# Cross attention and FFN block: engine orders changed, and a tile's four bias matmuls placed together behind its eight full ones

## The chip, the cores and the metric

One core of a Trainium2 chip. The metric is the device time of one execution in microseconds; the profile's span, from the first to the last instruction, is a little shorter. The kernel is written by hand: each engine has its own instruction stream, and semaphores join them.

## The reference

The input `x` is 1024 tokens of 256 values. Each token belongs to one of four experts by its id; the experts' weights are the four 256x256 matrices of `ctx`, which serve as gate, up and down weights alike. Behind it stands a feed forward part with ternary weights and activations rounded to 8 bits.

```python
h = layernorm(x)
e = min(clip(ids) // 3125, 3)
x = x + (silu(h @ ctx[e].T) * (h @ ctx[e].T)) @ ctx[e]
h = layernorm(x)
q(h) = clip(round(h * s), -128, 127) / s, s = 127 / max|h| of the row
w(W) = clip(round(W / g), -1, 1) * g, g = mean|W|
hid = silu(q(h) @ w(gate).T + gate_b) * (q(h) @ w(val).T + val_b)
out = x + q(hid) @ w(out).T + out_b
```

## The kernel before

Tokens are sorted by expert into 8 tiles of 128 rows. VectorE and TensorE work out the places from the ids, and GpSimd then gathers the rows of `x` tile by tile with indirect DMAs (`gather(t)`, L320, semaphore `x_in[t]`). The constants that this needs, `consts_sb`, come in one DMA of 1040 bytes a partition, with the triangle, the ones and the counting row in their last 768.

Attention runs in pairs of tiles. `stats1(b)` and `norm1_even(b)` (VectorE) and `norm1_odd(b)` (ScalarE) normalise, `make_rstd(b)` (GpSimd, L334) gives the reciprocal root. TensorE transposes (`transpose_h`, L865), multiplies (`product`, L877 and L885), ScalarE and VectorE make silu times value (`silu`, `make_gu`), TensorE transposes (`transpose_g`, L896) and multiplies again (`project`, L909 and L915), and VectorE adds (`add_y`). Tiles that hold a boundary between experts have extra entries, 3 and 4. Entry 5 is the last pair. While TensorE waits for the first rows it runs `warm` matmuls (L855), whose result nothing reads: one behind each of eleven register loads, and six more.

For each of the three weights, ScalarE sums the absolute values (`sum_weights(i, c)`, L466), TensorE adds over the partitions (`total_weights`), VectorE makes the thresholds (`make_gamma`), and then the weight is made ternary: ScalarE compares with one threshold (`find_side`, L472) and VectorE with the other (`quantise`, L591). Half of the output weight is instead made ternary by GpSimd alone (`quantise_out`, three instructions for each of two quarters, L386 to L391). It stands in GpSimd's order behind `split_bias` and ahead of `make_rstd2(0)`.

The feed forward part goes tile by tile, j = 0 to 7. `gate_value(j, c)` (L955, L959) computes 512 of the 1024 hidden values, c = 0 and 1, of gate and of value: four full matmuls, and then two bias matmuls of 32 rows which add the bias at exact precision. Bank 2+2c holds the gate half and bank 3+2c the value half. ScalarE makes `gate_act` (L544) from the gate bank and VectorE `make_hid` (L788) from both. VectorE finds the row's largest value and its scale (L798, L813, L803), GpSimd rounds the tile (L423), TensorE transposes it (`transpose_hidden`, L968), ScalarE copies it to SBUF (`hid_t`, L551), TensorE multiplies it by the output weight (`output`, L980), VectorE finishes (`finish`, L794), and GpSimd scatters the rows (L327). Each engine's order is as written in the code. TensorE's is

```python
for j in range(LAST):
    gate_value(j + 2, 0)
    transpose_hidden(j)
    gate_value(j + 2, 1)
    output(j)
```

with `transpose_q` for the pairs 2 and 3 inside j = 1 and 2. ScalarE's is, for each tile j, `gate_act` of half 0, the copy `hid_t` of tile j - 2, `gate_act` of half 1. `output(j)` for j over 0 waits for `finish(j - 1)`, since there is one output bank. Tile 7 is rounded in halves, by VectorE and GpSimd.

SP issues the DMAs of the weights: gate at once, value behind `x_in[1]` with the biases, output behind `x_in[3]`.

Of the kernel before, what the change touches and what calls it, by code (L numbers as in the profile page):

```python
# [15 lines left out]
P = 128  # L16
# [31 lines left out]
UPPER = TOK + TILES  # L48
ONES = UPPER + P // 2
IOTA = ONES + P // 2  # L50
TABLE = IOTA + P // 2


def build(nc, x, ids, consts, eyes, ctx_t, gate_t, val_t, out_t, gate_b, val_b, out_b, out):
    with ExitStack() as stack:
# [8 lines left out]
        consts_sb = sb("consts_sb", [P, TABLE], F32)  # L64
        eyes_sb = sb("eyes_sb", [P, 2 * P], F32)
        upper = consts_sb[:, UPPER:ONES].bitcast(F16)
        ones16 = consts_sb[:, ONES:IOTA].bitcast(F16)
        iota16 = consts_sb[:, IOTA:TABLE].bitcast(F16)
        any16 = consts_sb[:, UPPER:TABLE].bitcast(F16)
# [106 lines left out]
        o_ps = bank[6][:, 0:D]  # L176

        ids_in = sem("ids_in")
        consts_in = sem("consts_in")
        eyes_in = sem("eyes_in")  # L180
# [35 lines left out]
        w_out_made = sem("w_out_made")  # L216
# [59 lines left out]
        def _(sp):  # L276
# [30 lines left out]
        def _(pool):  # L307
# [75 lines left out]
            def quantise_out(c):  # L383
                part = slice(c * 512, (c + 1) * 512)
                pool.wait_ge(gamma_made, 9)
                pool.tensor_scalar(side[:, 2, part], w_sb[:, 2, part], half[:, 2:3], None,  # L386
                                   ALU.is_gt).then_inc(w_out_made, 1)
                pool.tensor_scalar(w_q[:, 2, part], w_sb[:, 2, part], neg_half[:, 2:3], None,  # L388
                                   ALU.is_lt).then_inc(w_out_made, 1)
                pool.wait_ge(w_out_made, 3 * c + 2)  # L390
                pool.tensor_tensor(w_q[:, 2, part], w_q[:, 2, part], side[:, 2, part],  # L391
                                   ALU.subtract).then_inc(w_out_made, 1)
# [14 lines left out]
            quantise_out(0)  # L407
            quantise_out(1)
# [11 lines left out]
            for j in range(TILES):  # L420
                pool.wait_ge(scale_h_made, j + 1)
                if j < LAST:
                    pool.tensor_scalar(hid[:, j % 2, :], hid[:, j % 2, :], scale_h[:, j:j + 1], LIFT,  # L423
                                       ALU.mult, ALU.add).then_inc(hid_rounded, 1)
                else:
                    pool.tensor_scalar(hid[:, 1, 512:HIDDEN], hid[:, 1, 512:HIDDEN], scale_h[:, LAST:TILES], LIFT,
                                       ALU.mult, ALU.add).then_inc(last_rounded[1], 1)
                if j == 1:
                    coefficients(2)
                    coefficients(3)  # L430
                if j < 6:
                    make_x1b(2 + j)
                if j >= 2:
                    scatter(j - 2)
# [4 lines left out]
        def _(act):  # L439
            nc.scalar.preload_act_table(ACT.Silu)  # L440
# [126 lines left out]
        def _(dve):  # L567
# [20 lines left out]
            def quantise(i, c):  # L588
                part = slice(c * 512, (c + 1) * 512)
                dve.wait_ge(side_made, 2 * i + c // 2 + 1 if i < 2 else 5)  # L590
# [27 lines left out]
                              ALU.is_equal).then_inc(route, 1)  # L618
            for j in range(TILES):
# [128 lines left out]
            norm1_even(1)  # L748
            make_gu(0)
            make_gamma(1)  # L750
            stats1(2)
            quantise(1, 0)
            norm1_even(2)
            stats1(3)
            make_gu(1)
            norm1_even(3)
# [14 lines left out]
            norm2_even(0)  # L771
            make_gu(5)
            find_scale(0)
# [3 lines left out]
            add_y(5)  # L777
            quantise(2, 2)
            quantise(2, 3)
            stats2_(2)  # L780
# [10 lines left out]
            def finish(j):  # L791
                dve.wait_ge(o_done, j + 1)
                dve.wait_ge(x1b_made, j + 1)
                dve.scalar_tensor_tensor(result[:, j, :], o_ps, deq_out[:, j:j + 1], x1b[:, j, :],  # L794
# [12 lines left out]
            for j in range(LAST):  # L807
# [14 lines left out]
                if j >= 2:  # L822
# [21 lines left out]
            finish(LAST - 1)  # L844
            dve.wait_ge(last_hidt_done, 2)
            dve.tensor_scalar(hid_t[:, 1, KH // 2:KH, :], last_hidt_ps[1], unlift[:, :], None,
                              ALU.add).then_inc(last_hidt_made[1], 1)
            finish(LAST)

        @block.tensor  # L850
        def _(pe):
            def warm(count):

                for _ in range(count):
                    pe.matmul(p_ps[0][:, 0:3 * P], ones16, any16, start=True, stop=True)  # L855
# [89 lines left out]
            def gate_value(j, c):  # L945
# [25 lines left out]
            def output(j):  # L971
                if j == 0:
                    pe.wait_ge(w_out_made, 6)
                    pe.wait_ge(w_q_made, 10)
                    pe.wait_ge(y_added, ADDED[-1])
                else:
                    pe.wait_ge(result_made, j)
                pe.wait_ge(hidt_made, j + 1)
                for k in range(KH):
                    last = pe.matmul(o_ps, hid_t[:, j % 2, k, :], w_out[:, k, :],  # L980
# [4 lines left out]
            pe.wait_ge(consts_in, 16)  # L985
# [22 lines left out]
            edge = []  # L1008
            for i in range(E - 1):
                edge.append(pe.value_load(edge_tile[0:1, i:i + 1], min_val=0, max_val=TILES - 1))  # L1010
                warm(1)
# [102 lines left out]
```

## Time and profile before

| | |
|---|---|
| median of 3 runs | 113.1 us (111.08 to 114.25) |
| the profiled execution, its own time | 111.83 us |
| its span | 110.0 us |
| mean granted TensorE clock | 0.933 |
| busy: TensorE, VectorE, ScalarE, GpSimd | 73.0, 68.6, 51.2, 54.3 us |

Busy times are sums over one execution; a busy TensorE counts matmuls that overlap in its pipeline. A timeline row gives the start, the time from the first start to the last end of the instructions merged in it, the engine and line, and their count.

### The profile page before, as it was taken

The page shows a single profiled execution, that of the slowest core. Times are in us where ns is not written, and L with a number is a line of the kernel's source. Part 1 is how long each engine was busy: PE and PEld are TensorE (multiplying, and loading weights), DVE is VectorE, ACT ScalarE, POOL GpSimd, SP SyncE. Part 2 cuts the span into 40 slices and gives each one's busy share as a digit, 9 for nine tenths or more (in the row PEclk, how much of TensorE's full clock was granted, in tenths as well). Part 3 has the DMA queues.
Part 4 walks back from the last instruction along what each step waited for, and adds up shares of the span by engine and source line. Part 5 has one row for each costly group of instructions (what it writes and reads, how often), then busy time and mean ns, then how long its engine had stood idle before and what let it go on. Part 6 is the DMA issues. An engine that isn't in the chain of part 4 may idle for free.

```text
span 110.0 us, 1446 instructions
## 1 busy us (share of the span) xinstructions
PE 73.0 (66%) x414; PEld 44.1 (40%) x414; DVE 68.6 (62%) x202; ACT 51.2 (47%) x80; POOL 54.3 (49%) x93
## 2 busy tenths in 40 slices
PE   0253779669499999600329582959599999994530
PEld 0132114547369988400217231214256545443420
DVE  0385777124795668601643875999986799799510
ACT  4045620594869614000373316268785873675200
POOL 7007668700420008999155045334885757953750
PEclk9999999999999999997555898599999999999997
DMA  2896469971000000100000000000001010111021
GB/s 34 240 365 262 101 165 306 226 311 46 0 0 6 0 0 1 6 1 0 0 3 0 0 6 3 0 0 0 0 3 48 0 54 0 48 48 48 21 75 48
DMA packets 3455, 6.81 MB, mean 62 GB/s; under 512 B 1528, under 2 KB 1912, under 8 KB 3448
## 3 DMA queue, kind: packets, MB, share of 16 engines
q1 hardware_dynamic: 2680, 4.63, 13.4%
q0 software_dynamic: 768, 2.10, 6.6%
q8 instruction: 3, 0.05, 0.2%
q14 instruction: 4, 0.03, 0.1%
HBM read 5.65 MB, written 1.05 MB: 61 GB/s over the span
## 4 chain that ended last, share of the span: by engine, by line
PE 34%; DVE 24%; ACT 12%; POOL 10%; issue 9%; DMA 5%; SPq 1%; POOLq 1%; ACTq 0%; DVEq 0%
PE bank L909 7%; PE bank L855 7%; PE bank L955 6%; DVE hid L788 6%; DMA w_sb<-gate_t 5%; DVE hid_max L798 5%; ACT w_abs L466 3%; POOL w_q L388 3%; POOL side L386 3%; PE bank L980 3%; PE bank L885 2%; POOL w_q L391 2%; PE bank L959 2%; ACT side L472 2%; PE bank L865 2%
## 5 line engine op out<-in xcount | busy, mean ns | idle before, releaser
L955 PE MATMUL bank<-w_q,qt 128*128 128x512 bf16 x64 | 17.8, 403 | 5.8 <-DVE hid L788 4.7
L544 ACT ACTIVATE gate_act<-bank,deq 128x512 f32<-128x512 f32 x16 | 10.9, 691 | 11.4 <-PE bank L959 11.2
L788 DVE SCALAR_TENSOR_TENSOR hid<-bank,deq,gate_act 128x512 f32<-128x512 f32 x16 | 11.7, 746 | 4.3 <-ACT gate_act L544 4.3
L334 POOL TENSOR_TENSOR rstd<-var_eps,minus_half 128x2 f32<-128x2 f32 x8 | 6.6, 833 | 14.6 <-DVE var_eps L675 14.5
L423 POOL TENSOR_SCALAR hid<-hid,scale_h 128x1024 f32<-128x1024 f32 x7 | 8.0, 1147 | 11.1 <-DVE scale_h L803 11.1
L320 POOL DMA_INDIRECT x_sb<-x,token_at x8 | 8.0, 998 | 8.0 <-DVE token_at L626 6.1
L909 PE MATMUL bank<-ctx_sb,gt 128*128 x32 | 9.5, 450 | 3.6 <-ACT gt L460 3.6
L478 ACT ACTIVATE h<-x_sb,shift,rstd 128x256 f32<-128x256 f32 x8 | 4.6, 592 | 12.8 <-DVE shift L679 12.8
L955 PEld LDWEIGHTS bank<-w_q,qt 128*128 128x128 bf16 x64 | 5.8, 101 | 11.9 <-DVE hid L788 5.4
L798 DVE TENSOR_REDUCE hid_max<-hid 128x1 f32<-128x1024 f32 (+1 forms) x8 | 9.2, 1154 | 0.3
L327 POOL DMA_INDIRECT out<-result,token_at x8 | 8.1, 1007 | 2.7 <-DVE result L794 1.7
L980 PE MATMUL bank<-w_q,hid_t 128*128 128x256 bf16 x56 | 7.3, 273 | 2.9 <-DVE result L794 2.5
L909 PEld LDWEIGHTS bank<-ctx_sb,gt 128*128 128x128 f32 x32 | 6.9, 225 | 5.4 <-issue 2.4
L896 PE MATMUL bank<-eyes_sb,gu 128*128 128x128 f32 x16 | 3.1, 322 | 8.9 <-DVE gu L687 8.9
L855 PE MATMUL bank<-consts_sb 128*128 128x384 f16 x17 | 7.4, 509 | 2.1 <-issue 2.1
L466 ACT ACTIVATE w_abs<-w_sb 128x1024 bf16<-128x1024 f32 x6 | 6.3, 1052 | 5.1 <-DMA w_sb<-gate_t 4.8
L877 PE MATMUL bank<-ctx_sb,ht 128*128 x32 | 7.8, 386 | 0.9 <-ACT ht L444 0.9
L687 DVE TENSOR_TENSOR gu<-gu,bank 128x512 f32<-128x512 f32 (+1 forms) x6 | 3.9, 642 | 7.1 <-ACT gu L454 7.1
L551 ACT ACTIVATE hid_t<-bank,unlift 128x1024 bf16<-128x1024 f16 x7 | 7.8, 1108 | 0.9 <-PE bank L968 0.9
L472 ACT ACTIVATE side<-w_sb,half 128x1024 bf16<-128x1024 f32 x5 | 5.5, 1142 | 5.6 <-DVE inv_gamma L586 5.6
L679 DVE SCALAR_TENSOR_TENSOR shift<-mean_var,rstd 128x2 f32<-128x2 f32 x8 | 2.1, 264 | 9.3 <-POOL rstd L334 7.5
L591 DVE SCALAR_TENSOR_TENSOR w_q<-w_sb,neg_half,side 128x512 bf16<-128x512 f32 x10 | 7.3, 745 | 0.4 <-ACT side L472 0.4
(118 smaller groups left out, 146.5 us busy)
## 6 DMA issues: line engine op xcount, KB each, us to landing
w_sb<-gate_t SPq DMA_DIRECT2D x2, 512.0 KB, 5.6
ctx_sb<-ctx_t SPq DMA_DIRECT2D x2, 512.0 KB, 7.6
w_sb<-val_t SPq DMA_DIRECT2D x2, 512.0 KB, 4.8
w_sb<-out_t SPq DMA_DIRECT2D x2, 512.0 KB, 8.9
consts_sb<-table SPq DMA_DIRECT2D x1, 130.0 KB, 2.9
eyes_sb<-eyes SPq DMA_DIRECT2D x1, 128.0 KB, 5.9
x_sb<-x,token_at POOLq DMA_INDIRECT x8, 5.5
out_b_sb<-out_b SPq DMA_DIRECT2D x1, 128.0 KB, 7.5
```

The lines of the kernel that those rows point to most:

```text
L320: pool.indirect_dma_start(out=x_sb[:, t, :], out_offset=None, in_=x[:, :], in_offset=bass.IndirectOffsetOnAxis(ap=token_at[:, t:t + 1], ax ...
L327: pool.indirect_dma_start(out=out[:, :], out_offset=bass.IndirectOffsetOnAxis(ap=token_at[:, t:t + 1], axis=0), in_=result[:, t, :], in_of ...
L423: pool.tensor_scalar(hid[:, j % 2, :], hid[:, j % 2, :], scale_h[:, j:j + 1], LIFT, ALU.mult, ALU.add).then_inc(hid_rounded, 1)
L466: act.activation(w_abs[:, :], w_sb[:, i, c * 1024:(c + 1) * 1024], ACT.Abs, accum_out=w_sum[:, i, c:c + 1]).then_inc(abs_summed[i], 1)
L544: act.activation(gate_act[:, j % 2, c * 512:(c + 1) * 512], gv_ps[2 * c], ACT.Silu, scale=deq[:, j, 0:1]).then_inc(gate_made, 1)
L551: act.activation(hid_t[:, m % 2, :, :], hidt_ps[m % 2], ACT.Identity, bias=unlift[:, :]).then_inc(hidt_made, 1)
L788: dve.scalar_tensor_tensor(hid[:, j % 2, part], gv_ps[2 * c + 1], deq[:, j, 1:2], gate_act[:, j % 2, part], ALU.mult, ALU.mult).then_inc(h ...
L798: dve.tensor_reduce(to, hid[:, j % 2, part], AXIS_X, ALU.max, apply_absolute_value=True).then_inc(done, 1)
L855: pe.matmul(p_ps[0][:, 0:3 * P], ones16, any16, start=True, stop=True)
L909: last = pe.matmul(y_ps[m % 2][:, s, :], gt[:, of % 2, (fb * 2 + s) * P:(fb * 2 + s + 1) * P], ctx_sb[:, expert[2 * of + s], fb, :], start ...
L955: pe.matmul(gv_ps[2 * c + i], qt[:, j, k, :], gate_val[i][:, k, c * 512:(c + 1) * 512], start=(k == 0), stop=False)
L980: last = pe.matmul(o_ps, hid_t[:, j % 2, k, :], w_out[:, k, :], start=(k == 0), stop=(k == KH - 1))
```

## The change

Each engine's order changes, some of the work changes engine, and the bias matmuls are regrouped:

- `quantise_out` is gone. ScalarE does `find_side(2, 0)` and VectorE `quantise(2, 0)` and `quantise(2, 1)` as for the other weights. The semaphore `w_out_made` is gone.
- `gate_value(j, 0)` issues its four full matmuls only. `gate_value(j, 1)` issues its four, then the bias matmuls of both halves, and raises `gv_done` by two behind the last.
- The constants are split: `consts_sb` without the last 768 bytes a partition, and a new `pairs_sb`, issued from ScalarE's queue.
- SP issues the value weights without a wait, the biases behind `x_in[3]`, the output weights behind `x_in[5]`. GpSimd issues five gathers ahead of its first `make_rstd`.
- 4 warm matmuls instead of 17. Other orders on TensorE, ScalarE and VectorE, as in the diff.
- `output(6)` has a bank of its own, and so does not wait for `finish(5)`. The second half of tile 7 is rounded by ScalarE.

```diff
             load_weights(0, 0)
...
-            sp.wait_ge(x_in[1], 16)
             load_weights(1, 0)
             load_weights(1, 1)
+            sp.wait_ge(x_in[3], 16)
             sp.dma_start(bias_sb[0:P // 2, :], gate_b).then_inc(bias_in, 16)
             sp.dma_start(bias_sb[P // 2:P, :], val_b).then_inc(bias_in, 16)
             sp.dma_start(out_b_sb[:, :], out_b.partition_broadcast(P)).then_inc(out_b_in, 16)
-            sp.wait_ge(x_in[3], 16)
+            sp.wait_ge(x_in[5], 16)
             load_weights(2, 0)
             load_weights(2, 1)
...
             pool.wait_ge(token_made, 1)
-            for t in range(4):
+            for t in range(5):
                 gather(t)
             make_rstd(0, var_eps, rstd, var_ready, rstd_made)
-            gather(4)
             gather(5)
...
             split_bias()
-            quantise_out(0)
-            quantise_out(1)
...
             for j in range(TILES):
-                pool.wait_ge(scale_h_made, j + 1)
                 if j < LAST:
+                    pool.wait_ge(scale_h_made, j + 1)
...
-                else:
-                    pool.tensor_scalar(hid[:, 1, 512:HIDDEN], hid[:, 1, 512:HIDDEN], scale_h[:, LAST:TILES], LIFT,
-                                       ALU.mult, ALU.add).then_inc(last_rounded[1], 1)
...
         def _(act):
+            act.dma_start(pairs_sb[:, :], pairs16).then_inc(pairs_in, 16)
...
             find_side(0, 1)
+            sum_weights(1, 0)
+            sum_weights(1, 1)
             norm1_odd(0)
             copy_ht(0)
-            sum_weights(1, 0)
-            sum_weights(1, 1)
+            find_side(1, 0)
             norm1_odd(1)
             silu(0)
             copy_ht(1)
-            find_side(1, 0)
             find_side(1, 1)
-            copy_gt(0)
             norm1_odd(2)
             silu(1)
+            copy_gt(0)
             copy_ht(2)
             norm1_odd(3)
+            sum_weights(2, 0)
             copy_gt(1)
             copy_ht(3)
-            sum_weights(2, 0)
+            sum_weights(2, 1)
             silu(2)
-            sum_weights(2, 1)
             silu(3)
-            copy_gt(2)
             silu(4)
+            find_side(2, 0)
             find_side(2, 1)
             act.wait_ge(made, 9)
+            copy_gt(2)
+            silu(5)
             norm2_odd(0)
-            silu(5)
             round_h2(0)
             round_h2(1)
             norm2_odd(1)
             copy_gt(3)
+            copy_qt(0)
             round_h2(2)
             round_h2(3)
-            copy_qt(0)
             copy_qt(1)
...
+            act.wait_ge(scale_h_made, TILES)
+            act.activation(hid[:, 1, 512:HIDDEN], hid[:, 1, 512:HIDDEN], ACT.Identity, scale=scale_h[:, LAST:TILES],
+                           bias=lift[:, :]).then_inc(last_rounded[1], 1)
...
+            quantise(0, 1)
             stats1(0)
-            quantise(0, 1)
+            quantise(0, 2)
             norm1_even(0)
-            quantise(0, 2)
             stats1(1)
+            make_gamma(1)
+            norm1_even(1)
             quantise(0, 3)
+            stats1(2)
+            make_gu(0)
+            norm1_even(2)
+            quantise(1, 0)
+            stats1(3)
+            make_gu(1)
+            norm1_even(3)
+            quantise(1, 1)
...
             add_y(0)
-            quantise(1, 1)
             quantise(1, 2)
+            quantise(1, 3)
             make_gu(2)
+            scale_bias()
+            make_gamma(2)
             make_gu(3)
-            quantise(1, 3)
             make_gu(4)
             add_y(1)
-            scale_bias()
-            make_gamma(2)
+            quantise(2, 0)
+            quantise(2, 1)
             add_y(2)
             add_y(3)
             stats2_(0)
             stats2_(1)
             norm2_even(0)
+            find_scale(0)
             make_gu(5)
-            find_scale(0)
             norm2_even(1)
             find_scale(1)
             add_y(4)
-            add_y(5)
             quantise(2, 2)
             quantise(2, 3)
+            add_y(5)
...
             finish(LAST - 2)
-            finish(LAST - 1)
             dve.wait_ge(last_hidt_done, 2)
...
+            finish(LAST - 1)
             finish(LAST)
...
                         pe.matmul(gv_ps[2 * c + i], qt[:, j, k, :], gate_val[i][:, k, c * 512:(c + 1) * 512],
                                   start=(k == 0), stop=False)
-                for i in range(2):
-                    rows = slice(32 * (CH * i + c), 32 * (CH * i + c + 1))
-                    last = pe.matmul(gv_ps[2 * c + i], coef_t[rows, j, :], bias_rows[rows, :],
-                                     start=False, stop=True)
-                last.then_inc(gv_done, 1)
+                if c == 0:
+                    return
+                for c in range(CH):
+                    for i in range(2):
+                        rows = slice(32 * (CH * i + c), 32 * (CH * i + c + 1))
+                        last = pe.matmul(gv_ps[2 * c + i], coef_t[rows, j, :], bias_rows[rows, :],
+                                         start=False, stop=True)
+                last.then_inc(gv_done, CH)
...
-            expert = []
-            for t in range(TILES):
-                expert.append(pe.value_load(expert_of[0:1, t:t + 1], min_val=0, max_val=E - 1))
-                warm(1)
...
-            pe.wait_ge(var_ready, 1)
-            warm(6)
+            warm(4)
             pe.wait_ge(eyes_in, 16)
+            total_weights(1)
             transpose_h(0)
...
             product(0)
             transpose_h(1)
+            product(1)
             transpose_g(0)
-            total_weights(1)
-            product(1)
+            transpose_h(2)
             project(0)
-            transpose_h(2)
             transpose_g(1)
             transpose_h(3)
             product(2)
             product(3)
+            transpose_g(2)
             product(4)
             total_weights(2)
-            transpose_g(2)
             project(1)
...
             transpose_g(5)
+            transpose_q(0)
             project(5)
-            transpose_q(0)
             gate_value(0, 0)
```

## Rows read from the trace of the kernel before

**Rows 1.** The page's slices: granted TensorE clock in tenths, 40 slices of 2.75 us.

```profile
PEclk9999999999999999997555898599999999999997
```

**Rows 2.** The chain of waits, middle of the span (start, us, what).

```profile
42.56 1.55 POOL side L386
...
51.23 0.69 POOL rstd L334
```

**Rows 3.** Timeline of VectorE (start, us, engine, line, operation, count).

```profile
44.65 0.17 DVE L675 TENSOR_SCALAR var_eps<-mean_var 128x2 f32<-128x2 f32 x1
...
54.83 0.17 DVE L707 RECIPROCAL scale_x<-step_x 128x2 f32<-128x2 f32 x1
...
67.28 1.41 DVE L788 SCALAR_TENSOR_TENSOR hid<-bank,deq,gate_act 128x512 f32<-128x512 f32 x2 [1.89 <-ACT gate_act L544]
```

**Rows 4.** The page's groups by line: busy us, mean ns of one, idle before.

```profile
L788 DVE SCALAR_TENSOR_TENSOR hid<-bank,deq,gate_act 128x512 f32<-128x512 f32 x16 | 11.7, 746 | 4.3 <-ACT gate_act L544 4.3
...
L472 ACT ACTIVATE side<-w_sb,half 128x1024 bf16<-128x1024 f32 x5 | 5.5, 1142 | 5.6 <-DVE inv_gamma L586 5.6
...
L591 DVE SCALAR_TENSOR_TENSOR w_q<-w_sb,neg_half,side 128x512 bf16<-128x512 f32 x10 | 7.3, 745 | 0.4 <-ACT side L472 0.4
```

**Rows 5.** Timeline of TensorE: two `project` of a pair.

```profile
44.02 1.89 PE L909 MATMUL bank<-ctx_sb,gt 128*128 x8
...
57.24 3.75 PE L909 MATMUL bank<-ctx_sb,gt 128*128 x8 [2.07 <-ACT gt L460]
```

**Rows 6.** Windows: stretch, length, busy us of each engine, clock, DMA share, GB/s.

```profile
20.00:30.00 10.00, 6.48 (x32) 4.84 (x31) 4.22 (x18) 7.57 (x13) 2.46 (x3) 1.00 0.45 153
...
66.00:75.00 9.00, 5.80 (x25) 1.82 (x26) 7.58 (x13) 4.42 (x9) 3.58 (x5) 0.81 0.00 1
```

**Rows 7.** Timeline of TensorE over one tile; then one line's durations, minimum/median/maximum ns.

```profile
91.42 1.03 PE L955 MATMUL bank<-w_q,qt 128*128 128x512 bf16 x4
92.38 0.39 PE L959 MATMUL bank<-bias_rows,coef_t 32*128 32x512 bf16 x2
92.70 0.62 PE L968 MATMUL bank<-eyes_sb,hid 128*128 128x128 f16 x8
93.16 1.03 PE L955 MATMUL bank<-w_q,qt 128*128 128x512 bf16 x4
...
94.64 1.03 PE L980 MATMUL bank<-w_q,hid_t 128*128 128x256 bf16 x8
95.52 1.03 PE L955 MATMUL bank<-w_q,qt 128*128 128x512 bf16 x4
...
L959 PE MATMUL bank<-bias_rows,coef_t x32: 384/385/605, 63.5 to 98.2; 32*128 32x512 bf16 x32
```

**Rows 8.** Timeline of ScalarE: `gate_act` of half 0 of tiles 3, 6, 7, and one copy.

```profile
80.19 0.69 ACT L544 ACTIVATE gate_act<-bank,deq 128x512 f32<-128x512 f32 x1 [0.99 <-PE bank L959]
...
92.81 0.69 ACT L544 ACTIVATE gate_act<-bank,deq 128x512 f32<-128x512 f32 x1 [1.72 <-PE bank L959]
93.39 1.11 ACT L551 ACTIVATE hid_t<-bank,unlift 128x1024 bf16<-128x1024 f16 x1
...
96.91 0.69 ACT L544 ACTIVATE gate_act<-bank,deq 128x512 f32<-128x512 f32 x1 [1.67 <-PE bank L959]
```

**Rows 9.** Timelines of TensorE and ScalarE in the front.

```profile
19.21 1.06 PE L865 MATMUL bank<-eyes_sb,h 128*128 128x128 f32 x4
...
15.84 0.60 ACT L478 ACTIVATE h<-x_sb,shift,rstd 128x256 f32<-128x256 f32 x1 [3.08 <-DVE shift L679]
```

**Rows 10.** DMA issues (us to landing): second gather, issued at 10.00, and sixth, at 17.13.

```profile
x_sb<-x,token_at POOLq DMA_INDIRECT x1, 3.5
...
x_sb<-x,token_at POOLq DMA_INDIRECT x1, 10.0
```

**Rows 11.** Timeline of TensorE: the transposes of tile 7.

```profile
103.43 0.61 PE L1060 MATMUL bank<-eyes_sb,hid 128*128 128x128 f16 x8
```

More of the change, by code:

```diff
@@ L47, with build @@
 TOK = IOTA8 + TILES
[L48 to L54, printed above, removed]
+TABLE = TOK + TILES
+def build(nc, x, ids, consts, pairs16, eyes, ctx_t, gate_t, val_t, out_t, gate_b, val_b, out_b, out):
     with ExitStack() as stack:
@@ L64, in build @@
         consts_sb = sb("consts_sb", [P, TABLE], F32)
+        pairs_sb = sb("pairs_sb", [P, 3 * P], F16)
         eyes_sb = sb("eyes_sb", [P, 2 * P], F32)
[L66 to L69, printed above, removed]
+        upper = pairs_sb[:, 0:P]
+        ones16 = pairs_sb[:, P:2 * P]
+        iota16 = pairs_sb[:, 2 * P:3 * P]
         tokens = consts_sb[:, TOK:TOK + TILES].bitcast(I32)
@@ L176, in build @@
         o_ps = bank[6][:, 0:D]
+        next_o_ps = bank[3][:, 0:D]
         ids_in = sem("ids_in")
         consts_in = sem("consts_in")
+        pairs_in = sem("pairs_in")
         eyes_in = sem("eyes_in")
@@ L215, in build @@
         w_q_made = sem("w_q_made")
-        w_out_made = sem("w_out_made")
         bias_scaled = sem("bias_scaled")
@@ L381, in coefficients @@
                 pool.tensor_copy(groups[:, :, :, 5:6], spread(scale_r2, 1)).then_inc(coef_made, 1)
[L383 to L392, printed above, removed]
             pool.wait_ge(token_made, 1)
-            for t in range(4):
+            for t in range(5):
                 gather(t)
@@ L589, in quantise @@
                 part = slice(c * 512, (c + 1) * 512)
-                dve.wait_ge(side_made, 2 * i + c // 2 + 1 if i < 2 else 5)
+                dve.wait_ge(side_made, 2 * i + c // 2 + 1)
                 dve.scalar_tensor_tensor(w_q[:, i, part], w_sb[:, i, part], neg_half[:, i:i + 1],
@@ L618, in _ @@
                               ALU.is_equal).then_inc(route, 1)
+            dve.wait_ge(pairs_in, 16)
             for j in range(TILES):
@@ L746, in add_y @@
                                                  ALU.mult, ALU.add).then_inc(y_added, 1)
[L748 to L756, printed above, removed]
             add_y(0)
-            quantise(1, 1)
             quantise(1, 2)
+            quantise(1, 3)
             make_gu(2)
+            scale_bias()
+            make_gamma(2)
             make_gu(3)
-            quantise(1, 3)
             make_gu(4)
             add_y(1)
-            scale_bias()
-            make_gamma(2)
+            quantise(2, 0)
+            quantise(2, 1)
             add_y(2)
@@ L854, in warm @@
                 for _ in range(count):
-                    pe.matmul(p_ps[0][:, 0:3 * P], ones16, any16, start=True, stop=True)
+                    pe.matmul(p_ps[0][:, 0:3 * P], ones16, pairs_sb[:, :], start=True, stop=True)
             def transpose_h(b):
@@ L972, in output @@
                 if j == 0:
-                    pe.wait_ge(w_out_made, 6)
-                    pe.wait_ge(w_q_made, 10)
+                    pe.wait_ge(w_q_made, 12)
                     pe.wait_ge(y_added, ADDED[-1])
+                elif j < LAST - 1:
+                    pe.wait_ge(result_made, j)
                 else:
-                    pe.wait_ge(result_made, j)
+                    pe.wait_ge(hid_made, CH * LAST + 1)
                 pe.wait_ge(hidt_made, j + 1)
                 for k in range(KH):
-                    last = pe.matmul(o_ps, hid_t[:, j % 2, k, :], w_out[:, k, :],
+                    last = pe.matmul(next_o_ps if j == LAST - 1 else o_ps, hid_t[:, j % 2, k, :], w_out[:, k, :],
                                      start=(k == 0), stop=(k == KH - 1))
                 last.then_inc(o_done, 1)
-            pe.wait_ge(consts_in, 16)
+            pe.wait_ge(pairs_in, 16)
             pe.wait_ge(route, 2)
@@ L1003, in _ @@
             pe.wait_ge(expert_made, 2)
-            expert = []
-            for t in range(TILES):
-                expert.append(pe.value_load(expert_of[0:1, t:t + 1], min_val=0, max_val=E - 1))
-                warm(1)
[L1008 to L1011, printed above, removed]
-            pe.wait_ge(var_ready, 1)
-            warm(6)
+            expert = [pe.value_load(expert_of[0:1, t:t + 1], min_val=0, max_val=E - 1) for t in range(TILES)]
+            edge = [pe.value_load(edge_tile[0:1, i:i + 1], min_val=0, max_val=TILES - 1) for i in range(E - 1)]
+            warm(4)
             pe.wait_ge(eyes_in, 16)
+            total_weights(1)
             transpose_h(0)
@@ L1061, in _ @@
                 last.then_inc(last_hidt_done, 1)
-            pe.wait_ge(result_made, LAST)
+            pe.wait_ge(result_made, LAST - 1)
             for k in range(KH):
@@ L1090 @@
     pairs = np.concatenate([np.triu(np.ones((P, P)), 1), np.ones((P, P)), np.tile(rows, (P, 1))], 1)
-    table[:, UPPER:] = np.ascontiguousarray(pairs.astype(np.float16)).view(np.float32)
     eyes = np.concatenate([np.eye(P, dtype=np.float32), np.eye(P, dtype=np.float16).view(np.float32),
@@ L1097 @@
         "table": lay(table),
+        "pairs16": lay(pairs.astype(np.float16)),
         "eyes": lay(eyes),
```

2 lines of the change are left out of this document (1 added, 1 removed).

## The prediction

> **What bounds the kernel now.** I read the page's slices first. The PEclk row [rows 1] shows TensorE at half clock in three slices (52 to 60 us) and in one more near 70, so TensorE had nothing to do ahead of them. Then the chain of waits. Between 42.56 and 51.23 us it runs through GpSimd alone: six passes over the two quarters of the output weight (L386, L388, L391), and only then `rstd2(0)` at 51.23 [rows 2]. The VectorE timeline says since when that instruction could have run: `var_eps2(0)` began at 44.65 and took 0.17, so its input was there at about 44.85 [rows 3]. So 51.23 - 44.85 = 6.4 us of the chain is work queued ahead of a step that everything waits for. TensorE idles meanwhile: its clock has fallen by the slice at 50 us [rows 1], and `project(5)` takes 3.75 us where the same eight matmuls took 1.89 at full clock [rows 5].
>
> From 78 us on another thing bounds: a loop between TensorE and ScalarE. In one tile TensorE starts the first half of gate/value at 91.42, its bias pair at 92.38, the hidden transposes at 92.70, the second half at 93.16, output at 94.64, and the next tile at 95.52: 4.10 us [rows 7]. ScalarE starts `gate_act` at 92.81 (1.39 behind TensorE's start), the transposed hidden copy at 93.39, and ends it at 94.50; output begins 0.14 later [rows 8]. That closes a ring: start of the tile, +1.39 ScalarE, +0.58 the copy, +1.11 its end, +0.14 output, +0.88 next start = 4.10, exactly the period. VectorE's half tile passes are 0.75 each [rows 4]; it isn't in this ring.
>
> **The change, part by part.** I write each part as an advance (minus) or a delay (plus) against the profiled span of 110.0.
>
> *The second norm.* `quantise_out` leaves GpSimd: six instructions, 8.6 us from 42.56 to 51.23 [rows 2]. Of them 6.4 us lay on the path (above); the rest ran beside VectorE's statistics. They come back as one `find_side` (1.14) on ScalarE and two `quantise` (0.75 each) on VectorE [rows 4]. ScalarE does its part behind `silu(4)`, while it would wait for VectorE; cost nothing, and 1.1 if that cover fails. VectorE's 1.5 us stand between `add_y(1)` and `add_y(2)`. Without them the edge products would be the later ones, so about half shows; that half is inside the front's figure below. GpSimd's `rstd2` is then issued at once: -6.4.
>
> *Behind it.* From `rstd2(0)` (51.23) to the end of `scale_x(0)` (54.83 + 0.17) it takes 3.8 us now; the profile has `make_gu(5)` and its wait for ScalarE inside. The change puts `find_scale(0)` first: 0.7 for rstd, 0.9 for the shift and the norms, 1.1 for the scale = 2.7, so -1.1. From 55.0 to `make_hid(0,0)` at 67.28 [rows 3] it takes 12.3. Here `project(5)` is at half clock: at full clock it is 1.9 shorter [rows 5]. `transpose_q(0)` moved ahead of it lets ScalarE copy `qt` while TensorE projects, which takes the copy (about 1.0) and the transposes (0.4) out of the line; the bias saves 0.4 (below): -3.7 if the clock is up, -1.8 if it isn't. TensorE will still have a gap of about 2.5 us ahead of `transpose_g(5)`. In 66 to 75 us, where it waits for the first hidden tile, the mean clock is 0.81 [rows 6]. I take the middle, -2.7. VectorE is the next to be late: add_y(4), two quantises, add_y(5) and two statistics end within 1 us of that point.
>
> *The front.* Thirteen of 17 warm matmuls go. The first transposes start at 19.21, behind the last of them, although ScalarE's `norm1_odd(0)` was done at 15.84 + 0.60 = 16.4 [rows 9]: 2.8 us of the front were warming. The routing table comes split, a small part by SP and 96 KB by ScalarE's queue: I take 0.6 for VectorE's earlier start, within 0 and 1.0. Against that, the value weights no longer wait for `x_in[1]`: 1 MB goes out behind the context while the gathers run. A gather landed in 3.5 us with only the context's rest beside it, and in 10.0 us with weights behind it [rows 10]. The second gather, then issued at about 9.4 instead of 10.0, would land at 12.9 or at 19.4; the first transpose comes 2.9 us behind (13.5 landed, 16.4 ready), at 15.8 or 22.3, against 19.21 now: from -3.4 to +3.1. The weights in the way here are half of those in the 10.0 row, and start later; I take a landing at 15.0, so -1.3. The other side: `x_in[5]` is issued before the output weights, which are held until it lands, so it comes at about 20.6 and not at 17.13 + 10.0 = 27.1 [rows 10]. Its statistics, now read at 27.1, come off the path, and `sum_weights(1)` no longer stands between `copy_ht(0)` and `silu(0)`. Following the queues, `make_gu(1)` is then some 3.5 us early; `sum_weights(2)`, `make_gamma(2)` ahead of `make_gu(3)`, and the quantises give back a good 1 us. I take -2.3 at the start of `stats2_(0)`. The clock may fall while TensorE waits for the first tiles (it would cost about 1.5), and that is inside the range: +1.5 to -4.5.
>
> The six small issues of `bias_rows` follow `scale_bias`, which comes before the second gamma and some us ahead of the first bias matmul; they cost nothing. The biases, the output bias and the output weights now wait on SP for `x_in[3]` and `x_in[5]`, each landing well over 5 us before its reader; if the output weights were 5 us later than I think, `sum_weights(2)` would be late.
>
> *The loop.* This is what the change pays. The first half's bias pair is gone from between the halves, and ScalarE is told of both halves only behind the last bias matmul. From the start of a tile: first half four matmuls, 0.86 (a 256-column matmul takes 0.88 / 8 = 0.11, so 512 columns 0.22), transposes 0.46 (92.70 to 93.16), second half 0.86, about 0.10 to the bias matmuls (92.38 - 91.42 less 0.86), their own 0.39 [rows 7], 0.04 to ScalarE: 2.71 instead of 1.39. The rest of the ring is as it was: 0.58 + 1.11 + 0.14 + 0.88 = 2.71. The period becomes 5.42 against 4.10, with TensorE idle 1.8 us in each. TensorE saves one pair and its change-over, 0.32 + 0.10 = 0.42 a tile, but it was not bound by its work.
>
> The 16.7 us between `gate_act` of tile 3 (80.19) and of tile 7 (96.91) [rows 8] become 5.42 x 4, plus 0.35 where four `qt` transposes stand inside tile 4 = 22.0: +5.3. Ahead of tile 3 the loop is not bound by the ring but by VectorE's second norms; only tile 3 itself has the longer way, +1.65, and tile 1 perhaps +0.25 at low clock. Loop: +7.2.
>
> *The end.* Behind the `gate_act` of tile 7, TensorE reaches the last transposes 103.43 - 96.91 = 6.5 us later [rows 8, 11]. Output of tile 6 no longer waits for the finish of tile 5, since it has a bank of its own; ScalarE rounds the second half at once (about 0.7) instead of GpSimd. I get 5.4: -1.1. What follows keeps its length.
>
> **The sum.** -2.3 - 6.4 - 1.1 - 2.7 + 7.2 - 1.1 = -6.4. Span 103.6; the profiled execution took 111.83, so it would take 105.4. Its own time lies 1.3 under the median of three; from the median, 113.1 - 6.4 = 106.7.
>
> **A rule of the skill.** First the row: a bias pair takes 0.39 us from the first start to the last end, and one such matmul alone 0.385 by its median [rows 7], so two of 32 rows each already run together. Four, at four different rows and into four banks, lie between 0.39 and 0.39 + 0.32; I take 0.39, the row that is nearest. The Trainium skill (TensorEngine Tiling (Array Packing), Tiling Modes) says that the four tiles of 32 rows work independently, and that changing the mode drains the engine. By that rule four take the time of one, and the trace agrees for two; its 0.10 us ahead of a bias pair is where the drain would be.
>
> The Trainium skill (DMA: Bandwidth & Descriptors, Queues, rings and completion order) says that each DMA engine goes round robin among its rows, packet by packet. By that the gathers would get their turn beside the value weights, which is rival (e); the 10.0 us row doesn't agree, the 3.5 us row does.
>
> **Rivals.** (a) *The loop isn't longer*, because ScalarE's copy finds a place elsewhere: then the total is 113.1 - 13.6 = 99.5. Against: the ring adds up to 4.10 to the hundredth, and the copy stays behind `gate_act` in the text. 0.10.
>
> (b) *The gathers starve* as the 10.0 us row did: the first transpose at 22.3, 4.4 us behind my figure: 106.7 + 4.4 = 111.1, no measurable change. 0.12.
>
> (c) *The four bias matmuls don't run together*: one more pair, 0.32, in each of seven tiles: +2.2, 108.9. 0.05.
>
> (d) *Slower*: the clock stays down in the loop, since TensorE now idles 1.8 us of each 5.42. At half clock the tile is 2.71 + 2.2 to ScalarE and 0.88 more behind, about 8.5 us, +3.1 a tile. From the second tile at low clock the gain falls under what can be measured, and at the third it is gone; all six make it 106.7 + 18.6 = 125.3. Against: in 20 to 30 us TensorE was busy for 6.48 of 10 us, a like share, and the clock stayed 1.00 [rows 6]. 0.06.
>
> (e) *The gathers aren't slowed* by the value weights, as in the 3.5 us row: the second lands at 12.9, and the front gains 2.1 more: 104.6. 0.12.
>
> **Chances and range.** My forecast 0.52 (own range 103.5 to 109.5), (a) 0.10, (b) 0.12, (c) 0.05, (d) 0.06, (e) 0.12, others 0.03. About 2% is what a measurement of this kernel can tell, given three runs 3% apart. Faster by over 2% (under 110.8): 0.52 + 0.10 + 0.05 + 0.12 + nearly half of (b) = 0.84; within: 0.10; slower 0.06. Range 102.0 to 111.4: it leaves out (a) and (d), and takes in (b) with the bounds of the front.
>
> **What would show it.** GpSimd free at about 43 us, with `rstd2(0)` directly behind its input and `scale_x(0)` at 45 (43 to 49 would still fit). `make_hid(0,0)` at 54.5. Tiles 4 to 7 with `gate_act` every 5.4 us, output always right behind the copy, and TensorE idle ahead of output. Four bias matmuls inside 0.40 us. A period near 4.1 means that the ring was misread. A first transpose later than 20 us means the gathers starved.

## The result and the profile after

The change made the kernel slower: 116.53 us median of four runs (115.5 to 116.8) against 112.84 (111.08 to 114.25), a ratio of 1.040 with a 95% interval of 1.024 to 1.057. The profiled execution took 116.8, its span is 115.0, its mean granted clock 0.873. Times here and below are medians of all executions of a kernel, while the ratios with their 95% intervals leave out executions more than 1.5% above the fastest of the same kernel, so a ratio isn't always the quotient of two medians.

Up to the feed forward part the forecast held. The page's slices and VectorE's timeline of the changed kernel, which answer to [rows 1] and [rows 3]:

```profile
PEclk9999999999999999959997695967999587695596
```

```profile
42.69 0.17 DVE L662 TENSOR_SCALAR var_eps<-mean_var 128x2 f32<-128x2 f32 x1
...
45.65 0.17 DVE L694 RECIPROCAL scale_x<-step_x 128x2 f32<-128x2 f32 x1
...
55.82 1.41 DVE L777 SCALAR_TENSOR_TENSOR hid<-bank,deq,gate_act 128x512 f32<-128x512 f32 x2 [1.20 <-ACT gate_act L527]
```

The variance comes 2.0 us early, `scale_x(0)` 9.2 us early and the first hidden pass 11.5 us early. Then it turns. ScalarE's `gate_act` of half 0 for tiles 3 to 7, and one copy, against [rows 8]:

```profile
73.71 0.69 ACT L527 ACTIVATE gate_act<-bank,deq 128x512 f32<-128x512 f32 x1 [3.20 <-PE bank L951]
...
81.15 0.69 ACT L527 ACTIVATE gate_act<-bank,deq 128x512 f32<-128x512 f32 x1 [4.31 <-PE bank L951]
...
86.57 0.69 ACT L527 ACTIVATE gate_act<-bank,deq 128x512 f32<-128x512 f32 x1 [2.30 <-PE bank L951]
87.16 1.11 ACT L534 ACTIVATE hid_t<-bank,unlift 128x1024 bf16<-128x1024 f16 x1
...
93.67 0.69 ACT L527 ACTIVATE gate_act<-bank,deq 128x512 f32<-128x512 f32 x1 [4.82 <-PE bank L951]
...
100.76 0.69 ACT L527 ACTIVATE gate_act<-bank,deq 128x512 f32<-128x512 f32 x1 [4.82 <-PE bank L951]
```

The periods, from one `gate_act` to the next, are 7.44, 5.42, 7.10 and 7.09 us. The 5.42 is the ring of the forecast to the hundredth. The others have TensorE at its low clock for part of the tile; the 7.44 also holds four `qt` transposes, which the forecast put at 0.35. TensorE's timeline, one tile at full clock and the start of the next, against [rows 7]:

```profile
83.86 1.03 PE L944 MATMUL bank<-w_q,qt 128*128 128x512 bf16 x4
84.72 0.61 PE L960 MATMUL bank<-eyes_sb,hid 128*128 128x128 f16 x8
85.17 1.03 PE L944 MATMUL bank<-w_q,qt 128*128 128x512 bf16 x4
86.13 0.39 PE L951 MATMUL bank<-bias_rows,coef_t 32*128 32x512 bf16 x4
88.41 1.06 PE L973 MATMUL bank<-w_q,hid_t 128*128 128x256 bf16 x8 [1.89 <-ACT hid_t L534]
89.28 1.90 PE L944 MATMUL bank<-w_q,qt 128*128 128x512 bf16 x4
90.97 1.06 PE L960 MATMUL bank<-eyes_sb,hid 128*128 128x128 f16 x8
```

The four bias matmuls take 0.39 us together, as much as a pair did. The bracket on L973 is the idle time: in each tile TensorE waits for ScalarE's copy, six times for 1.89 us and the last time for 1.30. At 89.28 four matmuls take 1.90 instead of 1.03: the clock has gone to 1.2 GHz. Three windows, of about a tile each, give the clock in their last column but two, against [rows 6]:

```profile
74.00:81.00 7.00, 5.40 (x33) 3.06 (x34) 3.54 (x7) 2.84 (x5) 1.78 (x3) 0.76 0.05 19
81.00:87.00 6.00, 3.63 (x32) 2.04 (x28) 3.34 (x7) 3.55 (x6) 1.39 (x3) 1.00 0.06 22
87.00:94.00 7.00, 4.98 (x27) 2.75 (x28) 3.75 (x8) 2.18 (x4) 5.09 (x6) 0.76 0.07 21
```

The front and `project(5)`, against [rows 9] and [rows 5], by TensorE and ScalarE:

```profile
15.94 1.46 PE L844 MATMUL bank<-pairs_sb 128*128 128x384 f16 x4 [6.84 <-issue]
...
17.48 1.09 PE L854 MATMUL bank<-eyes_sb,h 128*128 128x128 f32 x4
19.45 3.78 PE L866 MATMUL bank<-ctx_sb,ht 128*128 x8 [0.88 <-ACT ht L426]
...
48.06 3.50 PE L898 MATMUL bank<-ctx_sb,gt 128*128 x8
...
107.98 1.06 PE L1046 MATMUL bank<-eyes_sb,hid 128*128 128x128 f16 x8
```

The last of these are the transposes of tile 7 [rows 11]. The second and sixth gather, issued at 8.92 and 16.45, landed after 5.2 and 3.6 us (against [rows 10]):

```profile
x_sb<-x,token_at POOLq DMA_INDIRECT x1, 5.2
...
x_sb<-x,token_at POOLq DMA_INDIRECT x1, 3.6
```

### The profile page after: what moved, and what is told of

Its sections match the earlier page's. It is cut to its first block, busy times and chain, and to the rows that moved or that the text cites. A ratio compares the mean times of both kernels' runs of the same rounds, so it can differ in the third digit from the quotient of the medians.

```text
span 115.0 us, 1411 instructions
## 1 busy us (share of the span) xinstructions
PE 73.0 (64%) x397; PEld 48.9 (42%) x401; DVE 70.3 (61%) x204; ACT 52.3 (45%) x82; POOL 45.2 (39%) x86
## 4 chain that ended last, share of the span: by engine, by line
PE 51%; issue 13%; ACT 13%; DVE 11%; DMA 5%; POOL 2%; POOLq 1%; SPq 1%; ACTq 0%; DVEq 0%
PE bank L944 15%; PE bank L973 8%; ACT hid_t L534 7%; PE bank L866 7%; PE bank L898 6%; PE bank L960 5%; DMA w_sb<-gate_t 5%; PE bank L874 2%; PE bank L951 2%; PE bank L854 2%; DVE hid L777 2%; DVE x_sb L742 1%; PE bank L844 1%; DVE stats L656 1%; ACT gate_act L527 1%
## 5 line engine op out<-in xcount | busy, mean ns | idle before, releaser
L944 PE MATMUL bank<-w_q,qt 128*128 128x512 bf16 x60 | 20.3, 475 | 6.2 <-DVE hid L777 5.5
L973 PE MATMUL bank<-w_q,hid_t 128*128 128x256 bf16 x56 | 9.9, 336 | 12.6 <-ACT hid_t L534 12.6
L944 PEld LDWEIGHTS bank<-w_q,qt 128*128 128x128 bf16 x64 | 7.3, 121 | 13.4 <-DVE hid L777 5.9
L973 PEld LDWEIGHTS bank<-w_q,hid_t 128*128 128x128 bf16 x56 | 5.9, 113 | 15.7 <-issue 14.5
L866 PE MATMUL bank<-ctx_sb,ht 128*128 x32 | 9.5, 451 | 1.7 <-ACT ht L426 1.7
L577 DVE SCALAR_TENSOR_TENSOR w_q<-w_sb,neg_half,side 128x512 bf16<-128x512 f32 x12 | 8.7, 745 | 0.4 <-ACT side L454 0.4
L866 PEld LDWEIGHTS bank<-ctx_sb,ht 128*128 128x128 f32 x32 | 6.9, 225 | 3.5 <-issue 2.4
L960 PEld LDWEIGHTS bank<-eyes_sb,hid 128*128 128x128 f16 x56 | 5.9, 138 | 3.1 <-issue 2.8
L436 ACT ACTIVATE gu<-bank 128x512 f32<-128x512 f32 (+1 forms) x6 | 3.4, 562 | 8.0 <-PE bank L866 6.1
L656 DVE BATCH_NORM_STATS2 stats<-x_sb 128x6 f32<-128x256 f32 x16 | 6.1, 417 | 1.1 <-DMA x_sb<-x,token_at 1.1
```

Of the source, the lines that this page charges most:

```text
L577: dve.scalar_tensor_tensor(w_q[:, i, part], w_sb[:, i, part], neg_half[:, i:i + 1], side[:, i, part], ALU.is_lt, ALU.min).then_inc(w_q_mad ...
L866: last = pe.matmul(p_ps[n % 2][:, j * F:(j + 1) * F], ht[:, k, t, :], ctx_sb[:, expert[t], k, :], start=(k == 0), stop=(k == KD - 1))
L944: pe.matmul(gv_ps[2 * c + i], qt[:, j, k, :], gate_val[i][:, k, c * 512:(c + 1) * 512], start=(k == 0), stop=False)
L960: last = pe.transpose(hidt_ps[j % 2][:, k, :], hid_16[:, j % 2, k * P:(k + 1) * P, 0], eye16)
L973: last = pe.matmul(next_o_ps if j == LAST - 1 else o_ps, hid_t[:, j % 2, k, :], w_out[:, k, :], start=(k == 0), stop=(k == KH - 1))
```

## The experiments

Two theories were set against each other. R (ring and clock): the grouping alone lengthens the ring, and TensorE's clock falls with the gap that the ring leaves. C: the clock falls for another reason, such as the other orders or the missing warm matmuls.

**The grouping undone, all else kept.**

```diff
-                if c == 0:
-                    return
-                for c in range(CH):
-                    for i in range(2):
...
-                last.then_inc(gv_done, CH)
+                for i in range(2):
+                    rows = slice(32 * (CH * i + c), 32 * (CH * i + c + 1))
...
+                last.then_inc(gv_done, 1)
```

> The changed kernel, but each half's two bias matmuls stand behind that half's four full ones again and gv_done rises per half, as before. Theory R (ring and clock): the grouping alone puts ScalarE's gate_act, its hidden copy and TensorE's output in one line behind all twelve matmuls; the idle time of that line then drops TensorE's clock. Without the grouping the period of tiles 4 to 7 is 4.1 us, the clock stays up in them, and the time is the first gate/value hidden pass at 55.8 us (as in the changed kernel) + 29.6 (as before to gate_act of tile 7) + 12 to 13 behind it: span 97 to 99, time 99 to 101 us. Theory C (the clock falls for another reason, the other orders or the missing warm matmuls): the clock stays near 0.87 and the time over 106 us.

It took 99.95 us (99.86 to 100.95), a ratio to the kernel before of 0.893 (0.879 to 0.907), its clock 0.929. The `gate_act` of half 0 for tiles 5, 6 and 7:

```profile
77.82 0.69 ACT L527 ACTIVATE gate_act<-bank,deq 128x512 f32<-128x512 f32 x1 [1.15 <-PE bank L948]
...
81.92 0.69 ACT L527 ACTIVATE gate_act<-bank,deq 128x512 f32<-128x512 f32 x1 [1.68 <-PE bank L948]
...
86.02 0.69 ACT L527 ACTIVATE gate_act<-bank,deq 128x512 f32<-128x512 f32 x1 [1.67 <-PE bank L948]
```

The period is 4.10 us. Between this kernel and the changed one, where nothing but the grouping differs, lie 16.6 us. The period and the time are those of theory R; by theory C the time would have stayed over 106.

**The grouping alone, in the kernel before.** The same edit the other way round.

> The kernel before with the grouping of the bias matmuls and nothing else. Theory R: from the first hidden pass on it runs as the changed kernel does (44.9 us to gate_act of tile 7 instead of 29.6), so 15 us longer, 17 with the end: 126 to 130 us, clock in the loop toggling. Theory C: the ring alone, 7 us longer: 119 to 121 us, clock in the loop 1.00.

128.7 us (127.58 to 129.54) against 113.23 (111.62 to 115.44) on the same chip: 15.5 us slower. Its `gate_act` of tiles 5, 6 and 7:

```profile
97.68 0.69 ACT L544 ACTIVATE gate_act<-bank,deq 128x512 f32<-128x512 f32 x1 [3.97 <-PE bank L962]
...
104.77 0.69 ACT L544 ACTIVATE gate_act<-bank,deq 128x512 f32<-128x512 f32 x1 [4.82 <-PE bank L962]
...
111.86 0.69 ACT L544 ACTIVATE gate_act<-bank,deq 128x512 f32<-128x512 f32 x1 [4.82 <-PE bank L962]
```

The periods are 7.09, as in the changed kernel, and its clock is 0.857. So the clock falls by the grouping, with the old orders and all 17 warm matmuls in place, and theory C is out. This run and the one before it agree on the price from both sides, 15.5 and 16.6 us.

**The grouping kept, ScalarE's copy first.** The copy of tile j - 2 stands ahead of `gate_act` of tile j, half 0.

```diff
             for j in range(TILES + 1):
                 for c in range(CH):
-                    if j < TILES:
-                        act.wait_ge(gv_done, CH * j + c + 1)
...
                     if c == 0 and j >= 2:
                         m = j - 2
...
+                    if j < TILES:
+                        act.wait_ge(gv_done, CH * j + c + 1)
...
```

> The changed kernel, grouping kept; ScalarE copies the transposed hidden tile j-2 ahead of gate_act of tile j, half 0, and no longer between its halves. Theory R: the copy and output then run beside the second half's matmuls. What is left is hidden pass, first half, transposes, second half, bias, gate_act, hidden pass: 0.75 + 2.71 + 0.65 = 4.1 us, TensorE busy for 3.7 of it, clock up. Time 98 to 101 us. Theory G (the four bias matmuls together, or one raise of gv_done, are slow in themselves): the period stays at 5.4 or more, time over 107.

101.08 us (100.52 to 102.17), ratio 0.903 (0.889 to 0.918), clock 0.941:

```profile
81.76 1.11 ACT L527 ACTIVATE hid_t<-bank,unlift 128x1024 bf16<-128x1024 f16 x1 [1.78 <-PE bank L960]
82.97 1.27 ACT L536 ACTIVATE gate_act<-bank,deq 128x512 f32<-128x512 f32 x2
86.02 1.11 ACT L527 ACTIVATE hid_t<-bank,unlift 128x1024 bf16<-128x1024 f16 x1 [1.78 <-PE bank L960]
87.22 1.27 ACT L536 ACTIVATE gate_act<-bank,deq 128x512 f32<-128x512 f32 x2
```

The period is 4.25 us. The grouped matmuls and their single signal are not slow in themselves; the cost comes from the copy and the output that were put in line behind them. The other ring, from hidden pass to hidden pass through all twelve matmuls and `gate_act`, was expected at 4.1 and came out at 4.25, so it still costs a little more than the ungrouped 4.10.

**The gap filled.** Eight idle matmuls in each tile of the changed kernel, in the 1.89 us.

```diff
                     gate_value(j + 2, 1)
+                    for _ in range(8):
+                        pe.matmul(bank[(j + 1) % 2][:, 0:3 * P], ones16, pairs_sb[:, :], start=True, stop=True)
                 output(j)
```

> The changed kernel with eight idle matmuls (128x384, their result read by nothing) behind each tile's bias matmuls, in the 1.8 us in which TensorE waits for ScalarE's copy. It separates the ring from the clock. Theory R: the clock stays at 1.00 in the loop, the period of tiles 5 to 7 is 5.4 us at every tile, and the time is what the forecast's ring gave, 105 to 108 us. Theory C: no change of the time (116) or slower, as the matmuls add work and the clock falls anyway.

107.04 us (106.2 to 108.0), ratio 0.951 (0.937 to 0.964). The page's clock row, TensorE in one tile, and then ScalarE's tiles 3 and 5 to 7:

```profile
PEclk9999999999999999995799967999999999999999
```

```profile
88.25 0.39 PE L951 MATMUL bank<-bias_rows,coef_t 32*128 32x512 bf16 x4
88.58 1.47 PE L1040 MATMUL bank<-pairs_sb 128*128 128x384 f16 x8
90.54 1.03 PE L973 MATMUL bank<-w_q,hid_t 128*128 128x256 bf16 x8 [0.48 <-ACT hid_t L534]
```

```profile
72.10 0.69 ACT L527 ACTIVATE gate_act<-bank,deq 128x512 f32<-128x512 f32 x1 [1.54 <-PE bank L951]
...
83.28 0.69 ACT L527 ACTIVATE gate_act<-bank,deq 128x512 f32<-128x512 f32 x1 [2.30 <-PE bank L951]
...
88.70 0.69 ACT L527 ACTIVATE gate_act<-bank,deq 128x512 f32<-128x512 f32 x1 [3.15 <-PE bank L951]
...
94.13 0.69 ACT L527 ACTIVATE gate_act<-bank,deq 128x512 f32<-128x512 f32 x1 [3.15 <-PE bank L951]
```

From tile 4 to tile 7 the period is 5.42 each time, and the kernel became faster by more work. From tile 3 to tile 7 it took 22.03 us, where the forecast's ring gave 22.0, the kernel before 16.7 [rows 8] and the changed kernel 27.05. This separates the two shares: 116.53 to 107.04, 9.5 us, is the clock; 107.04 to 99.95, 7.1 us, is the ring. By the ratios they are 10.1 and 6.5, so each is good to about 1 us. The clock's share is only what these matmuls bought back: the row shows that the clock still fell ahead of tile 3, where the gaps are others.

**Three idle matmuls instead of eight.**

> The changed kernel with three idle matmuls in each tile's gap instead of eight (0.5 us instead of 1.3 of the 1.8). If any shorter gap holds the clock: 107 us as with eight. If the clock follows how much of the time TensorE is busy: it still falls in some tiles, 109 to 115 us.

108.37 us (107.72 to 109.75), ratio 0.976 (0.961 to 0.990), against 112.19 for the kernel before on the same chip. In its profile `gate_act` of tiles 6 and 7 stands at 88.42 and 93.84, 5.42 apart, and tile 3 to tile 7 took 22.03 again, so the clock stays up there too; part of the gap was enough to fill. Of the two expectations, 107 us if a shorter gap holds the clock and 109 to 115 if the clock falls again in some tiles, the profile bears out the first. Whether the 1.3 us to the run with eight are real stays open, as the two ran on different chips.

**The second norm alone.** The kernel before without `quantise_out`, with one `find_side` and two `quantise` more.

```diff
-            quantise_out(0)
-            quantise_out(1)
...
+            find_side(2, 0)
             find_side(2, 1)
...
             make_gamma(2)
+            quantise(2, 0)
+            quantise(2, 1)
```

> The kernel before with quantise_out moved from GpSimd to one more pass of ScalarE's find_side and two of VectorE's quantise, and nothing else. The forecast's step: rstd2(0) runs at once, -6.4, about half of VectorE's 1.5 us back, and some of project(5)'s half clock saved: 104 to 107 us. Rival: the freed 6.4 us are given back to make_gu(5), the gt copy and the low clock, which the new orders shortened as well: 108 us or more.

109.27 us (107.81 to 110.05), ratio 0.972 (0.933 to 1.010): the median is 3.7 lower, which the interval doesn't separate from no change. VectorE's timeline, of an execution of 110.05 us, shows where the rest went:

```profile
47.70 0.17 DVE L674 TENSOR_SCALAR var_eps<-mean_var 128x2 f32<-128x2 f32 x1
...
51.73 0.17 DVE L706 RECIPROCAL scale_x<-step_x 128x2 f32<-128x2 f32 x1
```

The wait for GpSimd is gone (4.2 us from variance to scale instead of 10.4), but the variance itself comes 3.05 later than in [rows 3], since the two `quantise` stand in line there (1.42) and VectorE first waits 1.22 for ScalarE's `find_side`, with `make_gamma(2)` directly ahead. In the changed kernel `make_gamma(2)` begins at 35.89, and the two `quantise` at 38.52 don't wait. So the 6.4 us needed the new order of VectorE too. The expectation of 104 to 107 was too low for this part by itself.

**Four warm matmuls instead of 17, in the kernel before.** The wait for `var_ready` ahead of the last six goes too, as in the changed kernel.

> The kernel before with four warm matmuls behind the eleven register loads, instead of one behind each and six more. Forecast's reading: the warm matmuls were the time from 10.3 to 19.4, so the first transposes could start at 16.4, 2.8 us early. Rival reading from the changed kernel (6.84 us in which TensorE does nothing while it loads): the loads take 0.6 us each by themselves and hid eleven of the warm matmuls, so the first transposes start at about 18.5, 0.7 early, and the clock is low for one stretch behind; time within 1 us of 113, either side.

113.23 us (111.2 to 114.11), ratio 1.014 (0.971 to 1.058): no change that can be measured. TensorE, after one row of the kernel before:

```profile
17.00 2.42 PE L855 MATMUL bank<-consts_sb 128*128 128x384 f16 x7 [0.16 <-issue]
```

```profile
15.68 1.46 PE L855 MATMUL bank<-consts_sb 128*128 128x384 f16 x4 [6.84 <-issue]
16.93 1.06 PE L865 MATMUL bank<-eyes_sb,h 128*128 128x128 f32 x4
18.88 3.44 PE L877 MATMUL bank<-ctx_sb,ht 128*128 x8 [0.89 <-ACT ht L444]
```

The eleven register loads take 6.84 us by themselves, 0.62 each, and 7.05 (9.95 to 17.00) with a warm matmul behind each, so those cost next to nothing. What costs is the seven that stand behind the last load, from 17.00 to 19.21; the four here take 1.25. The transposes came 2.3 us early in this execution; 1.1 of that is only that the loads began at 8.84 and not at 9.95, and `product(0)` took 3.44 instead of 1.99, which gives the other 1.2 back.

**The best of both: ungrouped, with TensorE's gaps filled.** One idle matmul behind each register load, 14 behind `project(4)`, 12 and 14 around the second tile. Of the edit only the last two parts are shown.

```diff
             project(4)
+            warm(14)
             transpose_g(5)
...
             transpose_q(1)
+            fill(12)
             gate_value(1, 0)
             gate_value(1, 1)
+            fill(14)
```

> The changed kernel without the grouping, with idle matmuls in TensorE's four gaps: one behind each register load, 14 behind project(4), 12 and 14 around the second tile's gate/value. By the clock's part in what is left (project(5) 3.26 instead of 1.9, gate/value of tiles 1 and 2 at half clock, product(0) 3.7 instead of 1.9): 96 to 98.5 us against 99.95 without them. Rival: VectorE and not the clock bounds tiles 0 to 2, so only project(5) and product(0) gain, or the idle matmuls are late for the work behind them: 99 to 101 us.

97.41 us (97.25 to 97.51), ratio 0.872 (0.858 to 0.887), clock 0.994. So what was left for the clock in the ungrouped kernel was some 2.5 us. The same with the grouping and the copy first:

> The same idle matmuls, with the bias matmuls grouped and ScalarE's copy ahead of gate_act. If the 0.42 us a tile that grouping saves TensorE counts once the clock is up everywhere: faster than the ungrouped one, under 97 us. If the ring hidden pass - twelve matmuls - gate_act bounds (4.26 a tile in the copy-first run against 4.10): 0.5 to 1.5 us slower than it.

100.11 us (100.04 to 102.36), ratio 0.897 (0.870 to 0.923): 2.7 slower than ungrouped. Its clock row, its `gate_act` of tiles 3 and 7, and then the same two of the ungrouped kernel:

```profile
PEclk9999999999999999999999999999999999999555
...
68.31 1.28 ACT L536 ACTIVATE gate_act<-bank,deq 128x512 f32<-128x512 f32 x2
...
85.99 1.27 ACT L536 ACTIVATE gate_act<-bank,deq 128x512 f32<-128x512 f32 x2
```

```profile
66.77 0.69 ACT L527 ACTIVATE gate_act<-bank,deq 128x512 f32<-128x512 f32 x1 [0.99 <-PE bank L952]
...
83.48 0.69 ACT L527 ACTIVATE gate_act<-bank,deq 128x512 f32<-128x512 f32 x1 [1.67 <-PE bank L952]
```

With the clock up in both until behind the loop, what grouping saves TensorE is still worth nothing. The low clock in this kernel's last three slices isn't what costs: from `gate_act` of tile 7 to the end it took 12.2 us, and 12.1 ungrouped. The difference is over the 0.5 to 1.5 expected: `gate_act` of tile 3 is already 1.5 us later, probably since up to there too the first half waits for the second, and the longer period makes it 2.5 at tile 7.

**Two idle matmuls a load.** In the 97.41 us kernel:

```profile
PEclk9999999999999999999999999999999999999997
...
19.20 3.73 PE L870 MATMUL bank<-ctx_sb,ht 128*128 x8 [0.88 <-ACT ht L426]
```

> The ungrouped, filled kernel with two idle matmuls behind each of the eleven register loads instead of one. In it product(0) still takes 3.73 us and not 1.99, though the page gives the clock as full. If TensorE really is at 1.2 GHz there and denser matmuls raise the clock ahead of it (0.64 us of them fit into the 0.66 us of a load, so they cost nothing): product(0) about 2.0 us and the time 95.5 to 97 against 97.4. Rival: it isn't the clock (the gathers or the weights landing at that time slow the reads): product(0) stays at 3.7 and the time at 97.4.

With two:

```profile
18.35 1.99 PE L870 MATMUL bank<-ctx_sb,ht 128*128 x8 [0.88 <-ACT ht L426]
```

96.69 us (96.52 to 97.01), ratio 0.870 (0.865 to 0.875). Its median is the lowest of all, 15.5 us under the kernel before; but it ran on another chip than the 97.41 us kernel, and their ratios, 0.870 and 0.872, don't tell the two apart. `product(0)` is 1.7 us shorter, though the slices of the page gave the clock as full in both; `gate_act` of tile 7 comes 0.4 us earlier (83.05).

## Why the prediction was wrong

The forecast was 106.7 and a range to 111.4; 116.53 came. Its steps, against the span of 115.0:

- *The second norm and what is behind it: right to 0.7 us.* `scale_x(0)` was done at 45.8 (45.2 by the sum), the first hidden pass began at 55.8 (54.8). Of the 1.0 us, 0.3 lie in the front, 0.3 between variance and scale, and 0.4 behind the scale, where `project(5)` took 3.50, nearly the low clock's 3.75, and the middle was assumed.
- *The front: right in its sum, partly by another way.* -2.0 at the variance for -2.3. The second gather landed in 5.2 us, at 14.1 for 15.0 forecast. "2.8 us of the front were warming" was partly wrong: the register loads went on until 17.00, 0.6 us behind the norm, and of the other 2.2 us the four warm matmuls that stay take 1.25. Then `product(0)` took 3.78 instead of 1.99, the clock's price that the forecast had only in its range. The Trainium skill (DMA: Bandwidth & Descriptors, Latency and other measured facts) gives about 600 ns as the floor of a `tensor_load`; the trace agrees, with 0.62 for each register load from a tensor.
- *The ring: right.* 5.42 us where the clock is up, four bias matmuls in 0.39, and 22.03 from tile 3 to tile 7 with the gap filled, for 22.0. Its share alone, by the fill and the ungrouped run, is 7.1 us, to about 1; forecast 7.2.
- *The clock in the loop: wrong, and this is the step that failed.* "Against: in 20 to 30 us TensorE was busy for 6.48 of 10 us, a like share, and the clock stayed 1.00 [rows 6]." From that, rival (d) got 0.06, and the sum had the loop at full clock but for 0.25 us at tile 1. The runs show the clock going up and down in it: first hidden pass to `gate_act` of tile 7 took 44.9 us and not 36.8 (+8.1), and the end to the last transposes 7.2 and not 5.4 (+1.8). With the 1.0 ahead of the hidden pass and 0.4 behind the last transposes that is the whole 11.4 us between 103.6 and 115.0. Rival (d) had priced the low clock at 3.1 a tile for whole tiles; on the chip it came in stretches and cost 1.7 in each of three of the last four tiles (5.0 of the 8.1), the rest ahead of tile 3. The idle matmuls, which took away most of it, bought 9.5 us, more than the 6.4 of gain that it had to eat up.
- The evidence was weak in a way that could be seen: one stretch with a like busy share doesn't settle what the clock will do. Another row with much the same share was at hand: in 66 to 75 us TensorE was busy for 5.80 of 9.00, and the clock was 0.81 [rows 6]. The forecast used that row for the gaps ahead of the first hidden tile and not for the loop. The Trainium skill (TensorE: Matmul & The Clock Gate, Loop structure matters more than you think) says that the loop nest decides whether matmuls stay at the high clock. The trace agrees: the same matmuls, grouped or not, had a mean clock of 0.857 and 0.873 where they were grouped, and of 0.933 and 0.929 where they weren't.

## What to carry to other kernels

When a change makes TensorE wait once in every step of a loop, price the wait twice: by the ring it lengthens, and by TensorE's clock. Follow the ring through the signals, not through the busy times: batching four small matmuls saved TensorE 0.42 us a tile (2.66 from the tile's start to the end of its last bias matmul, instead of 3.08) and cost 1.32 of period, because the first half's result was held until the second half was done. Where a wait can't be removed, matmuls that compute nothing may pay for themselves; here eight a tile bought 9.5 us.

## What the runs showed of the hardware

The page's clock row is full from the first slice on in every run, but early matmuls took nearly twice as long under it: `product(0)` 3.78, 3.73 and 3.44 us against 1.99, and 1.99 again with denser matmuls ahead. So in the front the durations tell more than the row. For half of the output weight GpSimd's six passes, three over each quarter, took 8.7 us (42.56 to 51.23), where ScalarE and VectorE need 1.14 and 1.5 for the same. The second gather, issued with 1 MB of value weights under way beside it, landed in 5.2 us, between the 3.5 and the 10.0 of before.
